# The end of the linear attention and mixture stage in another order on all engines, a bank for each group's Sinkhorn chain, and the rate of q by ScalarE squares

## What was changed

The statistics of q go from VectorE (`bn_stats`, `bn_aggr`) to ScalarE (squares with a running sum); GpSimd then scales the sum, adds epsilon and takes the power in the same two instructions. `add_beta` is done one sequence earlier, in the same place of GpSimd's order. Each group's chain has a PSUM bank of its own (1 and 2) and a semaphore pair of its own. The last steps of the linear attention and the whole mixture are written out in a new order on VectorE, ScalarE and TensorE: the linear attention's end stands ahead of or between the first nine half rounds of group 0, the second group's half rounds between the last ones of group 0 and through its top-eight, and the expert work behind them. The loop over the first sequences keeps its order apart from the q statistics.

```diff
-PUT_BANK, XG_BANK = (3, 5), (0, 7)
+PUT_BANK, XG_BANK = (3, 5), (7, 0)
+CHAIN_BANK = (1, 2)
+SUMS = S + NT * B * E // len(GROUPS)
...
             def q_rstd(b):
-                need(pool, c_qss, b + 1)
-                ch.step(pool_.tensor_tensor(sq_q[:, 1, :], mv_q[:, :, 1], eps6[:, 0:NT], ALU.add))
-                ch.wait()
-                pool_.tensor_tensor(sq_q[:, 0, :], sq_q[:, 1, :], half[:, 0:NT], ALU.pow).then_inc(c_qr, 1)
+                rstd(sq_q[:, :, :], c_qss, b + 1, c_qr)
...
-                if 0 <= i < B:
-                    add_beta(i)
+                if 0 <= i + 1 < B:
+                    add_beta(i + 1)
...
-            def q_stats(b):            # VectorE
-                ...
-                    ch.step(dve_.bn_stats(stat_q[:, t, :], banks[1][:, D * t:D * t + D]))
-                ...
-                    last = dve_.bn_aggr(mv_q[:, t, :], stat_q[:, t, :])
...
+            def q_squares(b):          # ScalarE, ahead of norm_q(b)
+                need(act, c_q_ps, b + 1)
+                for t in range(NT):
+                    last = act_.activation(junk_act[:, 6 + t, :], banks[1][:, D * t:D * t + D], ACT.Square,
+                                           accum_out=sq_q[:, 0, t:t + 1])
+                last.then_inc(c_qss, 1)
...
-                need(dve, e_half_ps, HALVES * g + h + 1)
+                need(dve, e_half_ps[g], h + 1)
-                    ch.step(dve_.reciprocal(col_recip[0:E * n, 0:n], banks[2][0:E * n, 0:n]))
+                    ch.step(dve_.reciprocal(col_recip[0:E * n, g, 0:n], banks[CHAIN_BANK[g]][0:E * n, SUMS:SUMS + n]))
...
             def sums(g, h):
...
-                    else:
-                        need(pe, e_cols, g)
...
```

More of the change, by code:

```diff
@@ L594, in clip @@
                 need(dve, e_logit_ps, g + 1)
-                dve_.tensor_scalar(gateT_e[0:rows, g, :], banks[1][0:rows, 0:S], 1e-6, None, ALU.max).then_inc(e_kT, 1)
+                dve_.tensor_scalar(gateT_e[0:rows, g, :], banks[CHAIN_BANK[g]][0:rows, 0:S], 1e-6, None, ALU.max).then_inc(e_kT, 1)
             def scales(g, h):
@@ L658, in spread, with winners @@
                 last.then_inc(e_put[0], 1)
-            def winners(b, t):
-                if t == 0:
-                    need(dve, e_putT_ps, b + 1)
+            def winners(b):
+                need(dve, e_putT_ps, b + 1)
                 if b == 0:
                     dve.wait_ge(c_kv_ps, B)
[L665 to L668, removed]
+                for t in range(NT):
+                    ch.step(dve_.tensor_tensor_reduce(out=keyed[:, b % 2, t, :], in0=banks[PUT_BANK[b % 2]][:, S * t:S * t + S],
+                                                      in1=slot_key[:, :, :].rearrange("p e m -> p (e m)"), scale=1.0,
+                                                      scalar=0.5, op0=ALU.mult, op1=ALU.max,
+                                                      accum_out=winner[:, b % 2, t:t + 1]))
             def takes(b):
@@ L681, in expert_residual, with turn_pairs, divide_dens, divide_nums @@
                                           xt, ALU.mult, ALU.add).then_inc(e_x, 1)
-            def divide(b, half_step=None):
-                need(dve, c_num_ps, b + 1)
[L685 to L698, removed]
+            def turn_pairs(b, i):
+                bank = (7, 6)[i]
+                for dt in range(ND):
+                    runs = banks[bank][:, S * dt:S * dt + S].rearrange("p (r q c) -> p q c r", q=HP_C, c=2)
+                    ch.step(dve_.transpose(turned_c[:, i, dt, :, :].rearrange("p q (c r) -> p q c r", c=2), runs))
+                ch.wait()
+            def divide_dens(b):
+                need(dve, c_num_ps, b + 1)
+                turn_pairs(b, 0)
+                dens = turned_c[:, 0, :, :, :].rearrange("p a q (h e) -> p (a q) h e", e=DC)[:, :, :, 0]
+                ch.step(dve_.tensor_scalar(den_c[:, 0, :, :, :].rearrange("p a q h -> p (a q) h"), dens, 1e-6, None, ALU.add))
+                ch.wait()
+                ch.step(dve_.reciprocal(den_c[:, 1, :, :, :].rearrange("p a q h -> p (a q h)"),
+                                        den_c[:, 0, :, :, :].rearrange("p a q h -> p (a q h)")))
+            def divide_nums(b):
+                turn_pairs(b, 1)
                 need(dve, c_aT_ps, b)
@@ L739, in dve_late @@
                 if 0 <= i < B:
-                    divide(i)
-                if i + 2 < B:
-                    q_stats(i + 2)
+                    divide_dens(i)
+                    divide_nums(i)
                 if 0 <= i + 1 < B:
@@ L750, in dve_late @@
                     row_stats(i - 1)
+            keys(B - 1)
+            divide_dens(B - 2)
+            queries(B - 1)
+            divide_nums(B - 2)
+            own_sums(B - 1)
+            row_norm(B - 4)
             out_bias(B - 3)
-            keys(B - 1)
-            queries(B - 1)
             clip(0)
-            divide(B - 2)
-            own_sums(B - 1)
+            divide_dens(B - 1)
+            out_norm(B - 3)
+            out_bias(B - 2)
+            divide_nums(B - 1)
+            row_stats(B - 3)
@@ L758, in dve_late @@
             scales(0, 0)
-            out_norm(B - 3)
+            out_norm(B - 2)
+            row_norm(B - 3)
+            out_bias(B - 1)
             scales(0, 1)
-            row_norm(B - 4)
+            row_stats(B - 2)
             scales(0, 2)
-            row_stats(B - 3)
+            out_norm(B - 1)
             scales(0, 3)
-            out_bias(B - 2)
+            row_norm(B - 2)
             scales(0, 4)
+            row_stats(B - 1)
             scales(0, 5)
-            divide(B - 1, 6)
+            row_norm(B - 1)
@@ L769, in dve_late @@
+            scales(0, 6)
             scales(0, 7)
-            out_norm(B - 2)
             scales(0, 8)
-            row_norm(B - 3)
+            clip(1)
             scales(0, 9)
             scales(0, 10)
+            scales(1, 0)
             scales(0, 11)
-            out_bias(B - 1)
+            scales(1, 1)
             scales(0, 12)
-            row_stats(B - 2)
+            scales(1, 2)
             scales(0, 13)
+            scales(1, 3)
             scales(0, 14)
+            scales(1, 4)
@@ L781, in dve_late @@
             scales(0, 15)
             apply_rows(0)
-            out_norm(B - 1)
+            scales(1, 5)
             top_eight(0, 0)
-            row_norm(B - 2)
+            scales(1, 6)
             top_eight(0, 1)
+            scales(1, 7)
             top_eight(0, 2)
-            row_stats(B - 1)
+            scales(1, 8)
             top_eight(0, 3)
+            scales(1, 9)
             picks(0)
-            row_norm(B - 1)
+            scales(1, 10)
             columns(0)
+            scales(1, 11)
@@ L793, in dve_late @@
             spread(0)
-            winners(0, 0)
-            winners(0, 1)
+            scales(1, 12)
+            winners(0)
+            scales(1, 13)
             takes(0)
[L797 to L805, removed]
+            scales(1, 14)
@@ L806, in dve_late @@
+            winners(1)
+            takes(1)
+            scales(1, 15)
             apply_rows(1)
@@ L808, in dve_late @@
             top_eight(1, 1)
+            winners(2)
             top_eight(1, 2)
+            takes(2)
             top_eight(1, 3)
+            winners(3)
             picks(1)
-            expert_residual(2)
+            takes(3)
+            expert_residual(0)
             columns(1)
             spread(4)
-            winners(4, 0)
-            winners(4, 1)
+            winners(4)
             takes(4)
-            expert_residual(3)
[L819 to L826, removed]
+            winners(5)
+            takes(5)
+            expert_residual(1)
+            winners(6)
+            takes(6)
+            expert_residual(2)
+            winners(7)
+            takes(7)
+            expert_residual(3)
+            expert_residual(4)
+            expert_residual(5)
+            expert_residual(6)
+            expert_residual(7)
         def act_late(act, copy_hT):
@@ L893, in kv_squares @@
                 last.then_inc(c_kvss, 1)
+            def q_squares(b):
+                need(act, c_q_ps, b + 1)
+                for t in range(NT):
+                    last = act_.activation(junk_act[:, 6 + t, :], banks[1][:, D * t:D * t + D], ACT.Square,
+                                           accum_out=sq_q[:, 0, t:t + 1])
+                last.then_inc(c_qss, 1)
             def norm_q(b):
@@ L939, in copy_gates @@
                 act_.activation(gate_e[:, :, b0:b1, :].rearrange("p t b e -> p t (b e)"),
-                                banks[1][:, S:S + NT * rows].rearrange("p (t r) -> p t r", t=NT), ACT.Copy).then_inc(e_gate, 1)
+                                banks[CHAIN_BANK[g]][:, S:S + NT * rows].rearrange("p (t r) -> p t r", t=NT), ACT.Copy).then_inc(e_gate, 1)
             def copy_xg(b):
@@ L954, in copy_y @@
                 last.then_inc(e_y, 1)
-            for i in range(-2, B + 2):
+            for i in range(-2, B - 2):
```

(216 more changed lines are left out.)

46 lines of the change are left out of this document (15 added, 31 removed).

## The program it belongs to

```python
def _L1_xattn_ref(q, k, v, mask, wq, wk, wv, ln_gamma, ln_beta, dense_w, dense_b):
    qh = _split_heads(_layernorm(q @ wq, ln_gamma, ln_beta))
    kh = _split_heads(_layernorm(k @ wk, ln_gamma, ln_beta))
    ...
    q_prime = jax.nn.relu(qh) + EPS_K
    k_prime = (jax.nn.relu(kh) + EPS_K) * em
    kv = jnp.einsum('bhnd,bhne->bhde', k_prime, vh)
    z = 1.0 / (jnp.einsum('bhnd,bhd->bhn', q_prime, k_prime.sum(axis=-2)) + EPS_K)
    att = jnp.einsum('bhnd,bhde,bhn->bhne', q_prime, kv, z)
    out = att.reshape(bsz, -1, D_MODEL) @ dense_w + dense_b
    return _layernorm(out, ln_gamma, ln_beta)

def _L1_ffn_ref(x, gate_w, experts):
    def sinkhorn(t):
        t = jnp.log(jnp.clip(t, EPS)) / TEMPERATURE
        for _ in range(SINKHORN_ITERS):
            t = t - jax.nn.logsumexp(t, axis=-2, keepdims=True)
            t = t - jax.nn.logsumexp(t, axis=-1, keepdims=True)
        return jnp.exp(t)
    gate_logits = jnp.einsum('bnd,de->bne', x, gate_w)
    competitive_gates = sinkhorn(gate_logits)
    vals, idx = jax.lax.top_k(jnp.swapaxes(competitive_gates, -1, -2), M)
    ...  # gather the routed tokens, one expert matmul each, scale, put back

x = x + jnp.tanh(g_xattn[1]) * _L1_xattn_ref(_layernorm(x, axis=-1), ctx_1024, ctx_1024, ...)
x = x + jnp.tanh(g_ffn[1]) * _L1_ffn_ref(_layernorm(x, axis=-1), ...)
```

## The kernel as it stood

| what | value |
|---|---|
| time, median of 3 runs | 793.78 us (793.48 to 793.88) |
| the profiled execution's own time | 791.95 us |
| its span | 789.9 us |
| mean granted clock of TensorE | 0.961 |
| TensorE, VectorE, ScalarE, GpSimd busy | 714.9, 465.1, 363.5, 367.4 us |
| shares of the chain that ended last | PE 74%, DVE 13%, POOL 5%, ACT 3% |

### One profiled run, no edit

One profiled execution on the slowest core, in us unless ns is written; L12 is line 12 of the kernel. 1 busy time (PEld: TensorE's weight loads), 2 busy tenths in 40 slices (PEclk: granted clock), 3 DMA queues, 4 the chain that ended last, 5 costly groups with the idle time before them and its releaser, 6 DMA issues.

```text
span 789.9 us, 11923 instructions
## 1 busy us (share of the span) xinstructions
PE 714.9 (91%) x3940; PEld 469.4 (59%) x3940; DVE 465.1 (59%) x1314; ACT 363.5 (46%) x957; POOL 367.4 (47%) x525
## 2 busy tenths in 40 slices
PE   6899999999999999999973589999879988989987
PEld 4445655556555565555642467776667776666665
DVE  3465657666676666666552346555447886546362
ACT  2456657466574665746550055554444443211111
POOL 4455554675546755457353345454223554224030
PEclk9999999999999999999998799999999998679999
DMA  8800000000000000000000100003000000000001
GB/s 277 268 6 1 1 1 1 1 0 1 2 1 1 1 2 0 2 1 1 1 1 1 54 1 1 1 1 108 1 0 1 1 1 0 1 1 2 27 27 54
DMA packets 17708, 16.84 MB, mean 21 GB/s; under 512 B 4080, under 2 KB 16624, under 8 KB 17648
## 3 DMA queue, kind: packets, MB, share of 16 engines
q1 hardware_dynamic: 16640, 15.55, 6.2%
q10 hardware_dynamic: 1008, 0.53, 0.2%
HBM read 13.99 MB, written 2.10 MB: 20 GB/s over the span
## 4 chain that ended last, share of the span: by engine, by line
PE 74%; DVE 13%; POOL 5%; ACT 3%; issue 2%; DMA 1%; POOLq 0%; SPq 0%; ACTq 0%; DVEq 0%
PE bank L1981 19%; PE bank L2026 8%; PE bank L2049 7%; PE bank L2034 7%; PE bank L2058 4%; PE bank L1008 4%; PE bank L2015 3%; PE bank L1053 2%; PE bank L1040 2%; PE bank L1285 2%; PE bank L1314 2%; PE bank L1062 2%; PE bank L1017 2%; PE bank L1030 2%; PE bank L1301 2%
## 5 line engine op out<-in xcount | busy, mean ns | idle before, releaser
L1581 POOL TENSOR_SCALAR attn<-attn,recip_a 128x512 f32<-128x512 f32 x128 | 88.9, 707 | 105.4 <-DVE recip_a L1727 105.4
L1883 ACT ACTIVATE attn<-attn,negmax 128x512 f32<-128x512 f32 x128 | 91.4, 714 | 83.8 <-DVE negmax L1721 83.8
L1981 PE MATMUL bank<-arena 128*128 128x512 f32 x256 | 122.6, 609 | 1.7 <-ACT arena L1837 1.7
L1575 POOL TENSOR_TENSOR rnorm<-sumsq,half 128x8 f32<-128x8 f32 x48 | 78.9, 1645 | 41.3 <-DVE sumsq L1703 41.2
L1721 DVE CUSTOM_DVE_ANT_0 attn<-bank,mask_row 128x512 f32<-128x512 f32 x128 | 83.2, 687 | 21.2 <-PE bank L2026 18.7
L1981 PEld LDWEIGHTS bank<-arena 128*128 128x128 f32 x256 | 45.3, 191 | 55.8 <-issue 51.0
L2026 PE MATMUL bank<-arena 64*128 64x512 f32 x256 | 72.9, 646 | 2.0 <-ACT arena L1854 1.9
L2034 PEld LDWEIGHTS bank<-ident,attn 128*128 128x128 f32 x512 | 58.7, 142 | 21.8 <-POOL attn L1581 12.1
L2034 PE MATMUL bank<-ident,attn 128*128 128x128 f32 x512 | 68.1, 276 | 3.7 <-DVE probsT L1733 2.5
L353 POOL TENSOR_TENSOR arena<-arena,recip_b 128x512 f32<-128x512 f32 x32 | 33.2, 1052 | 55.6 <-DVE recip_b L490 55.6
L1708 DVE TENSOR_TENSOR arena<-bank,rnorm 128x512 f32<-128x512 f32 x48 | 33.1, 690 | 25.2 <-POOL rnorm L1575 19.6
(11 more groups left out here) (226 smaller groups left out, 1544.2 us busy)
## 6 DMA issues: line engine op xcount, KB each, us to landing
head_tab<-in_head_weights SPq DMA_DIRECT2D x1, 3072.0 KB
head_tab<-in_L_ffn_experts SPq DMA_DIRECT2D x1, 2048.0 KB, 8.8
out<-x_all SPq DMA_DIRECT2D x8, 256.0 KB, 2.1
c_all<-in_ctx SPq DMA_DIRECT2D x3, 512.0 KB, 9.3
x_all<-in_x SPq DMA_DIRECT2D x3, 512.0 KB, 9.2
arena<-in_L_xattn_Wkv SPq DMA_DIRECT2D x2, 512.0 KB, 8.3
c_all<-in_ctx SPq DMA_DIRECT2D x2, 256.0 KB, 6.5
x_all<-in_x SPq DMA_DIRECT2D x2, 256.0 KB, 7.5
```

Source lines behind the costliest of these rows:

```text
L1575: pool_.tensor_tensor(rnorm[:, i, :], sumsq[:, i, :], half[:, 0:HA], ALU.pow).then_inc(a_rn, 1)
L1581: pool_.tensor_scalar(pr, pr, recip_a[:, n, side:side + 1], 1.0, ALU.mult, ALU.mult)\
L1883: act_.activation(pr, pr, ACT.Exp, bias=negmax[:, n, side:side + 1], scale=-1.0, accum_out=rowsum[:, n, side:side + 1]).then_inc(a_ex, 1)
L1981: last = pe_.matmul(banks[bank][:, :], xT_a[:, k, P * t:P * t + P], w[:, k, :], start=k == 0, stop=k == ND - 1)
```

## A guess before measuring

The prediction took the kernel as bound by order and latency, in the linear attention's loop and the stage's end; 3 + 8.6 + 6.8, 18 us less, gave 775.5 us, range 767 to 785.

## Timing with the edit

The kernel now needs 0.79% less time.

The kernel took 784.06 us (median of 20 runs, 780.84 to 789.04) against 792.4 us for the kernel before, run beside it (20 runs, 785.36 to 793.88). The ratio is 0.9921, with a 95% interval of 0.9898 to 0.9945. It is faster by 0.8% (about 6 us) by the ratio and by 8.3 us by the two medians, where 18 us less was forecast. The time lies just inside the forecast's range of 767 to 785 us, but the gain is under half of what was forecast, and at the 2% from which a kernel is called faster it counts as the same, to which the forecast gave 0.02. The runs of the kernel before lie in two groups, seven at 785.36 to 788.29 us and thirteen at 792.1 to 793.88. The profiled execution took 784.8 us, with a span of 783.0 us and a mean granted clock of 0.954.

A forecast was written before the change was run, and what follows sets the result against it.

The forecast's parts named there:

- The loop: 0.6 us an iteration, about 3 us: Linear attention's loop: q statistics leave a 12.84 us iteration's chain, but nearly full TensorE lets 0.6 us through, over five iterations.
- 15 half rounds and the second top-eight go from the path, 15 us: End of the stage: group 1's half rounds move ahead of the first gather, its top-eight beside expert work; 15 us saved.
- all 16 half rounds 0.55 us on the chain: Group 1's half rounds behind the first gather on TensorE in the kernel before, about 0.55 us each, 8.6 us.
- the 6.8 us of the second top-eight: Group 1's top-eight holds TensorE from 750.43 until the scatter at 757.21; running beside expert work, it leaves the path.
- The first gather no later than before, apart from the loop's 3 us: Before the expert work: group 0 gets group 1's half rounds between its own but loses the linear attention's pieces.
- The way to a slower kernel that the forecast named: Group 0's half round 9 waits for sequence 7's chain; if near 715, kernel end near 795 us; chance of slower 0.04.

## Afterwards

### Why the forecast was too large

The main cause of the measured 8 us is the move of q's statistics from VectorE to ScalarE. That move alone, on the old order, took the kernel to 780.6 us from 793.2; the new order and the two banks alone, with the statistics left on VectorE, took 790.2 us beside 791.7 (ratio 1.0012, interval 0.997 to 1.0054). The new order, with the fills that it was given, gave nothing net; on top of it the move of q is worth 6 us (790.2 to 784.1).

**The loop: 0.6 us an iteration, about 3 us, was right.** The forecast said that the statistics leave the chain through VectorE and GpSimd but that a nearly full TensorE lets only part through. Five iterations, as many as it counted, took 0.56 us less each (60.29 us for five against 63.09), and the one that it had read went from 12.84 to 12.23 us: TensorE's pause before the output projection shrank from 1.13 to 0.69 us, and little else was left to shrink. With the first iterations the stretch from the first to the last key projection went from 94.4 to 90.8 us. What the forecast did not see is a second effect, shown by the kernel with q's move alone. With VectorE relieved, TensorE's pause at the loop's end went from 2.85 to 0.83 us, and its clock stayed at 1.00 over 660 to 668 where before it fell from 0.77 to 0.50. With the old order kept, the way from there to the first gather took 55.3 us instead of 65.1. Not all of that is the clock: the same kernel without fills still took only 59.9 us there, at a mean clock of 0.64, and how the 9.8 us divide was not separated.

**"15 half rounds and the second top-eight go from the path, 15 us" failed in its size, and most of what is missing is here.** From the first gather to the end it went from 65.6 to 58.9 us, 6.7 less, not 15.4. The half rounds and the wait for the top-eight are gone there, as forecast, but they had never cost that much. The forecast gave all 16 half rounds 0.55 us on the chain. In the kernel before only the eight odd ones took that much (4.3 us together); the even ones took 0.06 to 0.22 us (1.3 us together), so 5.6 us could go, not 8.6. From the chain that ended last there, an even and an odd one:

```profile
733.09 0.22 PE bank L1238 x4
...
734.37 0.53 PE bank L1241 x4
```

The forecast also read the 6.8 us of the second top-eight, which the chain puts on VectorE, as time that TensorE stood still. TensorE's own timeline of the kernel before shows a scatter and expert matmuls in it; from 750.43 to 757.21 TensorE was idle for 1.43 and 0.70 us, 2.1 us in all:

```profile
751.10 1.89 PE L1314 MATMUL bank<-attn,arena 128*128 128x256 f32 x8
752.92 1.93 PE L1301 MATMUL bank<-head_tab,arena 128*32 128x256 f32 x32
756.28 0.23 PE L1256 MATMUL bank<-ident,pick_rows 32*32 32x32 f32 x2 [1.43 <-DVEq L642]
757.21 1.58 PE L1314 MATMUL bank<-attn,arena 128*128 128x256 f32 x4 [0.70 <-DVE x_all L680]
```

So about 7.7 us were there to be saved, less the 0.94 us of the one half round that stayed behind the gather, which is near the 6.7 measured. That is not the full account, since other things moved too. The clock was at 0.58 from 724.3 to 732, and in a run where 44 more fills kept it at nearly full behind the first gather this stretch was 55.6 us, 10.0 less than before: TensorE was idle there for 4.1 us against 8.3 in the kernel before, so more pauses had closed than those 2.1 us. Against it stands the finer mixing of the expert work. In the second group's sequences, eight gather matmuls in one block took 1.92 us on the chain before and 32 expert matmuls 1.86; now two halves of a gather take 1.06 each beside expert halves of 1.00 each, 0.2 and 0.14 us more a sequence. The first group's were cut in halves before as well, so this is about 1.4 us for four sequences.

**"The first gather no later than before, apart from the loop's 3 us" failed.** It came at 724.32 against 724.25, so the way from the loop to it grew by 3.2 us. The forecast let 15 half rounds go into the pauses of the first group's chain for nothing. Three measurements show the price, one profiled execution each. The new order alone took 71.9 us over this stretch where the kernel before took 65.1: what was saved behind the gather came back ahead of it. With q on ScalarE and no fills in either order, so both at a low clock (0.70 and 0.64), the new order's stretch was 63.3 us against 59.9. And as changed, with its fills, it was 68.3 against 55.3 for the old order with its fills. Without fills the price is thus smaller than what is saved behind the gather: there the new order took 211.9 us for the whole stage against the old order's 217.3, and 781.95 us in all against 785.99.

**What made that price so high is fills of a fixed number together with the clock; how much each did was not separated.** TensorE paused 1.6 and 1.7 us between 674 and 682, the clock fell, and over the next 28 us it stayed at its lower level, 1.2 GHz:

```profile
672.00:684.00 12.00, 8.58 (x56) 0.95 0.00 0
684.00:712.00 28.00, 27.79 (x136) 0.50 0.00 1
712.00:720.00 8.00, 8.00 (x64) 0.90 0.00 0
720.00:732.00 12.00, 11.35 (x55) 0.57 0.01 2
```

These are windows of the changed kernel. The four matmuls of an odd half round took 0.94 us there and 0.53 at full clock. Fifteen fills took 3.39 us, in front of a half round for which VectorE then waited 1.34 us. Interventions bear it out from both sides. Without any fills the kernel took 781.95 us (ratio 0.9852) in spite of a clock of 0.54 over 683 to 731, and with 44 more fills in TensorE's pauses it took 777.7 us (ratio 0.9831), against 784.06 (0.9921) for the change itself. In the profiled executions the stage took 218.0 us as changed, 211.9 without fills, 211.1 with 20 more in the two longest pauses and 210.9 with all 44. All three are level with the 211.8 us of the old order with q's move and its own fills, so better placed fills bring the new order up to the old one and are not shown to bring it further. The Trainium skill, "TensorE: Matmul & The Clock Gate", section "HAM oscillation — how this bites in real kernels", describes a kernel whose TensorE falls back to its lower clock in the waits between its bursts of matmuls. The waits there are of about 3 to 5 us, so the fall after the pauses of 1.6 and 1.7 us here is shown by this trace and not by that case.

**The way to a slower kernel that the forecast named, half round 9 of the first group waiting for sequence 7's whole chain, did not come about.** The last gate logits were done by 698.8, not near 715.

With what the order saved behind the gather given back ahead of it, what is left is the move of q. That the whole change has a median 3 us above that move alone is within what the two intervals leave open (0.9898 to 0.9945 and 0.9818 to 0.9934). It is not shown that the new order makes it slower.

### What to carry to other kernels

Work that is moved into another chain's pauses is not free: measure the stretch that receives it as well as the one that loses it, between marks that both kernels share. A wait on the chain that ended last is not yet time that the next engine stood still: before it is counted as saved, read that engine's own timeline over it (here 2.1 us of pauses in 6.8). A fill count that suits one clock can be wrong at the other; in these runs fills paid in pauses that a later step had to wait out anyway, and cost in front of a step that another engine waited for. A small relief on a neighbouring engine can be worth more than its own duration: here about 1 us of statistics an iteration brought 12 us, while TensorE also lost a long pause and kept its clock there, though what the clock alone gave was not separated.

### What the runs showed of the hardware

The time of one and the same kernel went with its mean granted clock. The kernel with the new order alone took 798.94 us at 0.944, 794.05 to 794.62 us at 0.950 and 787.46 us at 0.961. So a difference of 1% in time between two single runs can come with no change in the kernel.

The clock also fell without a pause that the profile shows. In the run with the most fills it went from 1.00 to 0.50 between 696 and 700 with TensorE busy for 3.98 of 4 us, in half rounds of narrow matmuls, and it stayed there through 12 us more of unbroken busy time, fills among it. Matmul ends are modelled in the profile, so short pauses may be hidden in that busy time. What would have kept the clock there was not tried.

The stages ahead of the change took different times in different executions of kernels that share them: the first key projection started between 564.8 and 571.9 us. In the two executions at 571.9 the granted clock was 0.86 over the first 20 us; in the ones at 564.8 to 567.2, but for one at 566.3 with 0.91, it was 1.00. So a span alone does not compare two versions of a late stage.
